# Three stages of a two-layer kernel: attention contracts 128 + 64 channels, the 8-window set is stored in pieces and its fold shared, the last convolution in 512-pixel blocks

### What is the reference?

```python
# layer 0; B, C, H, W = 2, 192, 128, 128; 128 groups of GS = 256 tokens, 4 heads of 48
qkv = xn @ wqkv_w + wqkv_b                      # 192 -> 3 x 192
shuf = take_along_axis(qkv, sort_idx)           # sorted by category
attn = softmax(einsum('bghqd,bghkd->bghqk', q2, k2) * hd ** -0.5)
o = einsum('bghqk,bghkd->bghqd', attn, v2)      # back in place, then:
x_aca = o @ proj_w + proj_b
# layer 1; CB = 64 channels of each image; nw = 4, 8, 12 windows a side
for nw in (4, 8, 12):
    s = H // nw; k = s + H % nw                 # 12: step 10, k 18, windows overlap by 8
    u4 = patches(xc, s, k)
    a = se(conv1x1(u4, w2)) + dwconv3x3(u4)
    out_list.append(fold_add(a) / cnt)          # halved where two windows share a row or column
out = conv1x1(concatenate(out_list, 1) + x, w3, b3)
```

### What was edited?

Attention: the first 128 channels are one matmul; the other 64 lie twice in the partitions, once for the queries' weights and once for the keys', and are contracted by pairs of 64-row matmuls in the two halves of the array. The rows are loaded with a second DMA for the copy. Values go by 128 + 64 rows without pairs. Windows: `f8` is stored in 16 pieces of 8 image rows, one after each of chunks 40 to 55; GpSimd folds 14 rows and VectorE the last 4, after its own window work; the halving comes ahead of placing the 4-set, with VectorE taking 8 of 11 shared row bands and 90 of 128 column rows (5 and 60 before). Last stage: 512 pixels a turn, six input slots, two output slots.

```diff
 # phase_attend
-        xs = sb("xs", [P, 2, QT, C])
-        xT = sb("xT", [KC, 2, GS])
+        xs = sb("xs", [P, 2, QT, 2 * P])
+        xT = sb("xT", [P, 2, GS])
...
                     for m in range(4):
-                        for k in range(2):
-                            mm = nc.tensor.matmul(pQK[:, m, :], wqkg[:, k, m, :], xT[:, k, :], start=(k == 0),
-                                                  stop=(k == 1))
+                        nc.tensor.matmul(pQK[:, m, :], wqkg[:, m, :], xT[:, 0, :], start=(m % 2 == 0), stop=False)
+                    for i in range(2):
+                        for w in range(2):
+                            few = slice(w * FEW, (w + 1) * FEW)
+                            mm = nc.tensor.matmul(pQK[:, 2 * w + i, :], few_qkg[few, i, :], xT[few, 1, :], start=False,
+                                                  stop=(i == 1))
...
 # phase_work
+        GP_ROWS = 14
+        FOLDED = 1 + 18 - GP_ROWS
...
-                for y in range(18):
+                for y in range(GP_ROWS):
...
+                for y in range(GP_ROWS, 16):
+                    gp.wait_ge(s_fold, y - GP_ROWS + 2)
+                    load_twelve(y + 2)
...
-                        sp.dma_start(d.f8.rearrange("c (y x) -> c y x", x=W), image[:, 0:H, 0:W]).then_inc(f8_out, 16)
+                    part = i - FIRST[12] - 40
+                    if 0 <= part < 16:
+                        some = slice(part * 8, (part + 1) * 8)
+                        sp.dma_start(d.f8.rearrange("c (y x) -> c y x", x=W)[:, some, :], image[:, some, 0:W]).then_inc(f8_out, 16)
...
-                place_four(ve, nc.vector.tensor_copy, 0)
-                ve.wait_ge(s_fold, 1)
+                for y in range(GP_ROWS, 18):
+                    ve.wait_ge(s_fold, y - GP_ROWS + 1)
+                    ve.wait_ge(tile_in[y % 2], 16 * (4 + y // 2 + 1))
+                    for x0 in (0, 10):
+                        if x0:
+                            ve.wait_ge(s_part, y - GP_ROWS + 1)
+                        dst, cols = pixels(field, 12, y, x0)
+                        ins = nc.vector.tensor_tensor(dst, dst, by_pixel(tile[:, y % 2, cols], 12), ALU.add)
+                        ins.then_inc(s_fold if x0 else s_part, 1)
+                ve.wait_ge(s_fold, FOLDED)
                 halved = lambda v: nc.vector.tensor_scalar(v, v, 0.5, None, ALU.mult)
-                halved(shared_rows(0, 5)).then_inc(s_half[0], 1)
+                halved(shared_rows(0, 8)).then_inc(s_half[0], 1)
                 ve.wait_ge(s_half[0], 1)
-                halved(shared_cols(0, 60))
+                halved(shared_cols(0, 90))
+                place_four(ve, nc.vector.tensor_copy, 0)
...
 # phase_last
-        TN = 1024
-        XB = 2
+        TN = 512
+        XB = 6
+        OB = 2
...
-                        gp.wait_ge(s_O, 2 * (i - XB + 1))
+                        gp.wait_ge(s_O, i - XB + 1)
```

More of the change, by code:

```diff
@@ L779, in phase_attend @@
         ones = sb("ones", [1, P])
[L780 to L787, removed]
+        FEW = C - P
+        g1 = sb("g1", [P, 2])
+        b1 = sb("b1", [P, 2])
+        b1w = sb("b1w", [P, 2, P])
+        wqk = sb("wqk", [P, 4, P])
+        wqkg = sb("wqkg", [P, 4, P])
+        few_qk = sb("few_qk", [P, 2, P])
+        few_qkg = sb("few_qkg", [P, 2, P])
+        wv = sb("wv", [P, 2, C])
+        wvg = sb("wvg", [P, 2, C])
         wp = sb("wp", [P, 2, C])
@@ L806, in phase_attend @@
         y = sb("y", [P, QT, C])
-        pX = ps("pX", [KC, 2, GS])
+        pX = ps("pX", [P, 2, GS])
         pQK = ps("pQK", [P, 4, GS])
@@ L883, in _ @@
                 wqkv, wb = a["L0_conv_wqkv_w"], a["L0_conv_wqkv_b"]
-                sp.wait_ge(cleared, 3)
+                sp.wait_ge(cleared, 4)
                 with nc.allow_non_contiguous_dma("small constants"):
-                    for k in range(2):
-                        for w in range(2):
-                            con_in(wqk[:, k, 2 * w:2 * w + 2, :].rearrange("p m (u e) -> p (m u) e", u=2)[:, :, 0:HD],
-                                   wqkv[k * KC:(k + 1) * KC, w * C:(w + 1) * C].rearrange("p (h e) -> p h e", h=HEADS))
+                    for w in range(2):
+                        con_in(wqk[:, 2 * w:2 * w + 2, :].rearrange("p m (u e) -> p (m u) e", u=2)[:, :, 0:HD],
+                               wqkv[0:P, w * C:(w + 1) * C].rearrange("p (h e) -> p h e", h=HEADS))
+                        con_in(few_qk[w * FEW:(w + 1) * FEW, :, :].rearrange("p m (u e) -> p (m u) e", u=2)[:, :, 0:HD],
+                               wqkv[P:C, w * C:(w + 1) * C].rearrange("p (h e) -> p h e", h=HEADS))
                     for u in range(2):
@@ L892, in _ @@
                                wb[0:2 * C].rearrange("(m u e) -> u e m", u=2, e=HD)[u])
-                    con_in(wv[:, :, :], wqkv[:, 2 * C:3 * C].rearrange("(k p) n -> p k n", k=2))
+                    con_in(wv[:, 0, :], wqkv[0:P, 2 * C:3 * C])
+                    con_in(wv[0:FEW, 1, :], wqkv[P:C, 2 * C:3 * C])
                     for u in range(2):
@@ L896, in _ @@
                                a["L0_conv_proj_w"].rearrange("(p u e) n -> u e p n", u=2, e=HD)[u])
-                    con_in(g1[:, :], a["L0_conv_g1"].rearrange("(k p) -> p k", k=2))
-                    con_in(b1[:, :], a["L0_conv_b1"].rearrange("(k p) -> p k", k=2))
+                    for t, v in ((g1, a["L0_conv_g1"]), (b1, a["L0_conv_b1"])):
+                        con_in(t[:, 0:1], v[0:P].rearrange("(p o) -> p o", o=1))
+                        for w in range(2):
+                            con_in(t[w * FEW:(w + 1) * FEW, 1:2], v[P:C].rearrange("(p o) -> p o", o=1))
                     con_in(brow[:, 0:C], wb[2 * C:3 * C].rearrange("(a n) -> a n", a=1))
@@ L905, in load @@
                     sp.wait_ge(s_X, g + 1)
-                    sp.dma_start(xs[:, half, :, :], xs_v[bass.ds(g, 1)]
+                    sp.dma_start(xs[:, half, :, 0:C], xs_v[bass.ds(g, 1)]
+                                 .rearrange("a p t c -> (a p) t c")).then_inc(xs_in[half], 16)
+                    sp.dma_start(xs[:, half, :, C:2 * P], xs_v[bass.ds(g, 1), :, :, P:C]
                                  .rearrange("a p t c -> (a p) t c")).then_inc(xs_in[half], 16)
@@ L1061, in _ @@
                 te.wait_ge(made, 3)
-                te.wait_ge(con, 16 * 14)
+                te.wait_ge(con, 16 * 19)
                 te.wait_ge(pre_dv, 1)
                 for m in range(4):
[L1065 to L1069, removed]
+                    few = slice(m // 2 * FEW, (m // 2 + 1) * FEW)
+                    nc.tensor.matmul(pQK[:, m, 0:1], wqk[:, m, :], b1[:, 0:1], start=True, stop=False).then_inc(pre_pe, 1)
+                    nc.tensor.matmul(pQK[:, m, 0:1], few_qk[few, m % 2, :], b1[few, 1:2], start=False,
+                                     stop=True).then_inc(pre_pe, 1)
+                nc.tensor.matmul(pO[:, 0, 0:C], b1w[:, 0, :], wv[:, 0, :], start=True, stop=False)
+                nc.tensor.matmul(pO[:, 0, 0:C], b1w[0:FEW, 1, :], wv[0:FEW, 1, :], start=False, stop=False)
                 nc.tensor.matmul(pO[:, 0, 0:C], ones[:, :], brow[:, 0:C], start=False, stop=True).then_inc(pre_pe, 1)
@@ L1075, in rows_turned @@
                 def rows_turned(gg, half, f):
-                    te.wait_ge(xs_in[half], gg * 16 + 16)
+                    te.wait_ge(xs_in[half], gg * 32 + 32)
                     te.wait_ge(s_xc, f + 1)
                     for t in range(QT):
-                        for k in range(2):
-                            mm = nc.tensor.transpose(pX[:, k, t * P:(t + 1) * P], xs[:, half, t, k * KC:(k + 1) * KC],
-                                                     ident[:, :])
+                        px = slice(t * P, (t + 1) * P)
+                        nc.tensor.transpose(pX[:, 0, px], xs[:, half, t, 0:P], ident[:, :])
+                        mm = nc.tensor.transpose(pX[:, 1, px], xs[:, half, t, P:2 * P], ident[:, :])
                     mm.then_inc(s_X, 1)
@@ L1096, in values @@
                     for t in range(QT):
-                        for k in range(2):
-                            mm = nc.tensor.matmul(mV[:, t, :], xT[:, k, t * P:(t + 1) * P], wvg[:, k, :],
-                                                  start=(k == 0), stop=(k == 1))
+                        px = slice(t * P, (t + 1) * P)
+                        nc.tensor.matmul(mV[:, t, :], xT[:, 0, px], wvg[:, 0, :], start=True, stop=False)
+                        mm = nc.tensor.matmul(mV[:, t, :], xT[0:FEW, 1, px], wvg[0:FEW, 1, :], start=False, stop=True)
                     mm.then_inc(s_V, 1)
@@ L1237, in _ @@
                 ve.sem_inc(s_V, 1)
-                nc.vector.memset(wqk[:, :, :, :], 0.0).then_inc(cleared, 1)
+                nc.vector.memset(wqk[:, :, :], 0.0).then_inc(cleared, 1)
+                nc.vector.memset(few_qk[:, :, :], 0.0).then_inc(cleared, 1)
                 nc.vector.memset(bqk0[:, :], 0.0).then_inc(cleared, 1)
```

(66 more changed lines are left out.)

### What did one profiled run look like?

One profiled execution on the slowest core, in us unless ns is written; L12 is line 12 of the kernel. 1 busy time (PEld: TensorE's weight loads), 2 busy tenths in 40 slices (PEclk: granted clock), 3 DMA queues, 4 the chain that ended last, 5 costly groups with the idle time before them and its releaser, 6 DMA issues. The chain is left out here.

```text
span 6849.1 us, 104610 instructions
## 1 busy us (share of the span) xinstructions
PE 5791.8 (85%) x35919; PEld 4210.9 (61%) x35982; DVE 3484.1 (51%) x8322; ACT 2568.6 (38%) x5597; POOL 1703.9 (25%) x1916
## 2 busy tenths in 40 slices
PE   6777776899999999988888888898788985998947
PEld 4444444577777777766767767677777874455412
DVE  5777776655555555542222223222245444877732
ACT  3444443355555555542423324231000001577423
POOL 0005643952000000011011110110222224395631
PEclk8777777899999999999999999997799997999978
DMA  3333562255434441047777877875587775676767
GB/s 98 95 98 87 136 174 75 96 162 168 116 112 112 116 117 35 28 126 219 223 239 227 255 216 219 257 222 169 143 220 205 202 206 209 181 221 163 223 202 238
DMA packets 980110, 1131.44 MB, mean 165 GB/s; under 512 B 245666, under 2 KB 822633, under 8 KB 957547
## 3 DMA queue, kind: packets, MB, share of 16 engines
q1 hardware_dynamic: 722144, 872.29, 42.9%
q0 software_dynamic: 68224, 180.44, 8.9%
q10 hardware_dynamic: 189450, 74.79, 4.9%
HBM read 708.14 MB, written 479.33 MB: 173 GB/s over the span
## 5 line engine op out<-in xcount | busy, mean ns | idle before, releaser
L1712 DVE TENSOR_TENSOR f_g<-f_g,f_h 128x2048 f32<-128x2048 f32 x98 | 224.7, 2293 | 862.6 <-ACT f_g L1655 862.6
L1910 PE MATMUL j_p<-j_w,j_s 128*128 128x192 f32 x3072 | 563.5, 335 | 94.9 <-DMA j_std<-summed_pixels 94.9
L1425 POOL DMA_DIRECT2D f_side<-f_h x392 | 231.2, 597 | 1558.3 <-ACT f_h L1647 758.3
L1910 PEld LDWEIGHTS j_p<-j_w,j_s 128*128 128x128 f32 x3072 | 521.0, 196 | 120.1 <-DMA j_std<-summed_pixels 92.3
L1268 DVE TENSOR_REDUCE a_mxs<-a_pS 128x4 f32<-128x1024 f32 x256 | 313.5, 1225 | 521.3 <-PE a_pS L1107 521.3
L1604 PE MATMUL f_pB<-f_h,f_TB 32*128 32x240 f32 x1568 | 461.7, 417 | 121.8 <-issue 51.2
L1202 ACT ACTIVATE a_eT<-a_pT 128x512 f32<-128x512 f32 x512 | 305.4, 596 | 675.0 <-PE a_pT L1116 675.0
L2482 DVE SCALAR_TENSOR_TENSOR w_pC<-w_u,w_wp,w_pC 128x289 f32<-128x289 f32 (+4 forms) x976 | 467.8, 555 | 82.1 <-PE w_pC L2380 79.8
L1655 ACT ACTIVATE f_g<-f_pB 128x2048 f32<-128x2048 f32 x98 | 184.0, 1877 | 848.4 <-DMA summed_pixels<-f_g 497.4
L1194 ACT ACTIVATE a_e<-a_pS,a_nmx 128x256 f32<-128x256 f32 x1024 | 474.9, 475 | 53.7 <-DVE a_nmx L1269 53.5
L2380 PE MATMUL w_pC<-w_u,w_diag 128*128 128x306 f32 (+4 forms) x1376 | 487.4, 493 | 7.9 <-DVE w_acc L2492 7.9
(11 more groups left out here) (303 smaller groups left out, 12467.8 us busy)
## 6 DMA issues: line engine op xcount, KB each, us to landing
summed_pixels<-f_g SPq DMA_DIRECT2D x98, 1024.0 KB, 12.1
j_s<-summed_pixels SPq DMA_DIRECT2D x128, 768.0 KB
tile_weights<-taps_flat SPq DMA_DIRECT2D x128, 392.0 KB, 4.9
f_xn<-xhat_tiles SPq DMA_DIRECT2D x98, 512.0 KB, 3.8
f_TA<-tile_weights SPq DMA_DIRECT2D x98, 512.0 KB, 10.1
f_TB<-ring_weights SPq DMA_DIRECT2D x98, 512.0 KB, 11.8
f_g<-xhat_tiles SPq DMA_DIRECT2D x96, 512.0 KB, 3.7
ring_weights<-taps_flat SPq DMA_DIRECT2D x112, 392.0 KB, 4.8
```

Source lines behind the costliest of these rows:

```text
L1910: nc.tensor.matmul(dst, s[:, n % 2, px, c, b * P:(b + 1) * P], w2[:, c, :], start=(c == 0), stop=False)
```

### How long did it take before?

| what | before |
|---|---|
| time, median of 3 (lowest to highest) | 6849.94 us (6834.17 to 6851.87) |
| the profiled execution: time, span | 6851.36 us, 6849.1 us |
| busy share: PE, DVE, ACT, POOL | 85%, 51%, 38%, 25% |
| L1194 ACT, exp, 128x256, x1024: mean of one | 475 ns |
| L1268 DVE, maxima, 128x1024, x256: mean of one | 1225 ns |
| L2492 DVE, 128x648 add, in the timeline | 0.83 us |
| L2589 PE, matmuls of the last stage | x768, first start 6611.7 us |
| chain of waits, `f` loaded in the last stage | 12.54 us to land |
| granted clock over the span | 0.899 |

### What did the forecast say?

The prediction took attention to be bound by TensorE's matmuls. Gains of 70 us (attention), 18 us (store in pieces) and 18 us (last stage), less 7 us at the windows' end, made 99 us, so 6751 us, range 6700 to 6810.

### Did it help?

Faster: a run takes 1.2% less time than it did.

The kernel takes 6756.69 us (median of 4, 6749.15 to 6767.01) against 6843.19 us for the kernel before (median of 4 on record with it): a ratio of 0.9875, 95% interval 0.9854 to 0.9895, so 86.5 us faster.

What follows compares the result with a forecast made beforehand.

Steps and rivals of the forecast that it cites:

- sum of 99 us: Whole kernel: attention 70 us, last stage 18 us and store in pieces 18 us won, end of windows 7 us lost.
- 30 us at most: Last stage: gain over 16 old turns if six slots hide the load that waits for a free slot; 18 us counted.
- TensorE works two times 12.6 to 12.9 us: Last stage before: TensorE's work within two turns of 30.2 us, the rest being a load awaiting a free slot.
- wait behind more loads: Last stage: its constants would wait behind more loads, one reason to count 18 us instead of 30 us.
- 70 us forecast: Attention: gain counted from turning 8 of 16 queries-and-keys records into pairs, reduced from 93 us over 128 turns.
- lose 0.72 us a turn by pairs: Attention, queries and keys: 8 of 16 records become pairs, so a turn loses 0.72 us, over 128 turns 93 us.
- that is tight, so I count 70: Attention: copy, maxima and exps need 3.9 us against 4.1 us of matmuls left, so 70 us counted, not 93.
- 18 us forecast: Windows, 12-set: the single store halts everything once, losing 22 us; storing in pieces wins 18 us.
- 7 us lost forecast: End of window phase: placing starts after VectorE's halving and later loads cost more than ScalarE saves; 7 us lost.
- GpSimd's fold is no longer late: End of window phase: the change would end the lateness of GpSimd's fold; no separate size given.
- some 6 us: End of window phase: ScalarE's 17.9 us of placing and halving would shrink by some 6 us.
- The strongest way to a slower kernel: Attention wins nothing, held by maxima and exps; smaller transfers bind last stage; placing loses 25 us: about 6885 us; slower 0.03.

### Why was the prediction right, and which of its terms were not?

The forecast was 6751 us, the time is 6756.69 us. Its sum of 99 us stands against 86.5 us measured (94.4 us between the two traces), but it is the sum of two errors in opposite directions: attention won 38 us less than forecast and the last stage 29 us more. That they nearly cancel is luck. The forecast also started from 6849.94 us, 6.8 us above the median that the result is set against, which brought 6751 us closer to the measured time.

**The main cause of the measured outcome is the last stage, 47.4 us of the 94.4 us.** With this stage put back alone the kernel took 6815.56 us, and with four slots of 512 pixels in it, on the same chip, 6759.58 us. Before, with two slots of 1024 pixels, a slot's load was asked for only when its matmuls had ended, and TensorE waited for it in every pair of turns; now the loads run ahead and the DMA engines are full (share 1.04 at 302 GB/s, from 0.60 to 0.90 at 184 to 265 GB/s). The forecast had the mechanism, a load that starts only when a slot is free and that more slots hide, and counted 18 us of "30 us at most". The term that failed is "TensorE works two times 12.6 to 12.9 us" a pair of turns. Both durations belong to the first turn of a pair. After an idle time of 7.33 us TensorE ran 4 us at a granted clock of 0.50, which is 1.2 GHz, and then at 1.00; the second turn of a pair took 10.54 us where the timeline shows it by itself. So a pair of turns was 22.5 to 23.6 us of work and 5.5 to 7.3 us of idle time, and not 25.5 and 4.7 us. (Even 4.7 us would make 33 us over the seven gaps between eight pairs, and not 30 us.) In the new stage the last four turns of 512 pixels, as many pixels as two old turns, take 20.86 us at a clock of 1.00, against 23.62 us for the last two turns before, at 0.88. From first to last matmul the stage takes 189.4 us instead of 226.5 us, 37.1 us less. Of these, some 11 us are fewer busy microseconds at the higher clock (184.3 us before, 172.9 us after), and some 26 us less idle time (42.8 us before, 17.2 us after). Another 7.4 us come at the front, where the forecast said that the constants would "wait behind more loads": their DMA landed after 12.9 us instead of 18.7 us. From the first load of `f` issued to the first matmul it took 25.0 and 25.2 us in both kernels with blocks of 1024 pixels, and 13.6 to 17.6 us in the six with blocks of 512, whether with two, four or six slots. The constants are issued right behind the first slot's loads, 2 MB of them with 1024 pixels and 1 MB with 512, and what follows made no difference that can be seen. The remaining 2.9 us are the shorter store at the end.

Depth is what pays: two slots of 512 pixels made the stage 25 us longer than two of 1024, four slots 79 us shorter than two, and the fifth and sixth nothing that can be seen (213.1 us with four, 215.0 us with six). More slots of 1024 pixels were not run, so what the smaller blocks are worth by themselves stays open.

**Attention: 70 us forecast, 32.2 us measured.** The step that queries and keys would lose 0.72 us a turn by pairs was right (0.75 us). The step "that is tight, so I count 70", a discount for the chain through maxima and exps, was the wrong discount: with the values' second matmul padded to 128 rows the turn fell on to 13.18 us and the kernel to 6690.44 us (ratio 0.9750), while TensorE's two waits a turn stayed at 0.31 to 0.33 us each, so that chain binds nowhere in that range. What was left out is the values' new form. Their matmuls now alternate between 128 and 64 rows, the load of the next weights isn't hidden behind the matmul where the height changes (0.23 us of idle load unit, 0.52 us from one to the next instead of 0.33), and the stretch grew from 1.50 to 2.08 us. A turn so won 0.75 us at queries and keys and 0.1 us at the scores, and lost 0.58 us at the values: 0.27 us, or 35 us over 128 turns. With the same four matmuls in the order 128, 128, 64, 64 it was 1.69 us and the kernel took 6714.97 us (0.9786), so the order alone accounts for 0.39 of the 0.58 us, and the two changes that remain for the other 0.19 us. The Trainium skill, TensorEngine Tiling (Array Packing), section Key Properties, says: "Changing tiling mode (not just tile) drains the TensorE". By that rule the values pay at every change and the pairs of queries and keys once. The trace agrees: the load unit idles 0.23 us at each change of the values and once, for 0.33 us, ahead of the pairs of 64 rows, and not at all between these pairs and the scores' 48 rows.

**The store in pieces: 18 us forecast, 21.3 us measured** between the traces. The step was right: the stalled window went from 70 to 159 PE records, and 21.1 us of the gain lie in the 12-set, whose windows the single store had halted. That the single store blocked SyncE's queue itself for 26.5 us is read from the trace; the store wasn't put back alone.

**The end of the windows' phase: 7 us lost forecast, 8.9 us measured.** The size was right, its make-up only in part. The step "GpSimd's fold is no longer late" names a lateness that wasn't there: in the kernel before the fold ended at 6552.4 us and the halving began at 6566.4 us, when the placing was through. Moving four fold rows to VectorE therefore won nothing. They keep VectorE 24.3 us, of which it waits 4.4 us for a tile, and the placing starts 30.1 us after the last window instead of 8.7 us. Against these 21.3 us stand the 10.6 us of ScalarE's halving that no longer follow the placing, and 2 us less for the placing itself. ScalarE's halving shrank by 4.7 us, from 10.6 to 5.9 us, where "some 6 us" were forecast. That placing now waits for the halving was a smaller part: with the placing put back ahead of it the phase ended 2.4 us earlier, in one trace. How much the rows alone cost wasn't run.

The strongest way to a slower kernel, in which attention wins nothing and the smaller transfers bind the last stage, didn't come. The last stage is bound by transfers now, at 302 GB/s, a level that is still faster than the old alternation.

What lies outside these four terms makes 2.4 us of the difference between the traces. The convolution's matmuls, untouched in all of them, lasted 1702 to 1719 us over the eight traces, so 2.4 us say nothing.

### What carries over to other kernels?

Before taking a busy engine's time per turn as the floor of a stage, look at the granted clock in its rows: a floor read while the engine waits in every turn is too high, here 12.6 us for a turn right behind an idle time, where the next turn took 10.5 us and as many pixels in the new stage 10.4 us. The chain of waits showed only the first of each two turns; the timeline of the engine shows both. Hold loads ahead in more and smaller slots, as the same bytes in four slots instead of two gave the whole gain, and stop when the DMA share is 1. When a contraction of 192 is cut into 128 + 64, pair the 64s or pad them to 128, and don't alternate heights: 64 rows of zeros under the values' weights were worth 66 us more in this attention.

### What did the runs show of the hardware?

- Alternating matmuls of 128 and 64 contracted rows cost 0.52 us each (192 columns, float32), ones of equal height 0.33 us inside a run.
- The idle time of the load unit goes with some changes of shape and not with others: 0.23 us from 128 to 64 rows and back, 0.23 us from 128 columns to 48 under equal rows, 0.33 us from 128 rows to pairs of 64, none listed from pairs of 64 to pairs of 48.
- A matmul over 64 rows without a partner isn't cheaper than one over 128: in the order 128, 128, 64, 64 the two of 128 rows took 0.85 us and the two of 64 rows 0.84 us.
- After 7.33 us without a matmul TensorE worked at a granted clock of 0.50 for 4 us, then at 1.00; a turn of 48 records took 12.88 us there and 10.54 us where the clock was full.
- Small DMAs behind large ones: the 192 bias values, issued behind the first slot's loads, landed in 18.7 us behind 2 MB and in 12.9 us behind 1 MB, though more bytes followed them in the second case (6 MB held in all, against 4 MB).
- VectorE's copies of 128x512 took 0.60 us by the median, but up to 3.55 us in the kernel before while GpSimd was adding in the same memory; in the kernel after, with GpSimd idle, none took over 0.63 us. That GpSimd's work is the cause wasn't tested.
